# Start of a two-layer attention kernel: clears, late loads and counters placed behind the first normalised x and splits, and the first batch's key terms stored from ScalarE's queue

**Trace summary.** How to read it: one execution, slowest core, us unless ns; L and a number is a source line. 1 busy time by engine, 2 the same in 40 slices (tenths; PEclk the granted TensorE clock), 3 DMA queues, 4 the chain that set the end, 5 groups by cost and what they waited for, 6 DMA issues and landing times. The chain is left out here.

```text
span 960.3 us, 19659 instructions
## 1 busy us (share of the span) xinstructions
PE 786.6 (82%) x6789; PEld 350.1 (36%) x6789; DVE 692.3 (72%) x1214; ACT 589.9 (61%) x1161; POOL 326.4 (34%) x623
## 2 busy tenths in 40 slices
PE   1078998888998888889853269999999999999994
PEld 0034454444444454445332013333333333333332
DVE  4166766685757867575736569898999999999952
ACT  1136666565675666547652038777787778777882
POOL 3234544455455545534443011131313131313120
PEclk9579999899999999989985559999999999999997
DMA  4433402424223252401124130303030303030000
GB/s 131 105 85 90 120 24 62 117 68 122 52 75 96 62 131 68 119 16 38 32 66 108 37 73 2 74 14 75 13 74 14 74 13 74 13 74 13 3 14 12
DMA packets 51999, 58.96 MB, mean 61 GB/s; under 512 B 9062, under 2 KB 43830, under 8 KB 51894
## 3 DMA queue, kind: packets, MB, share of 16 engines
q1 hardware_dynamic: 51420, 57.31, 24.6%
q10 hardware_dynamic: 480, 0.39, 0.1%
HBM read 29.48 MB, written 27.30 MB: 59 GB/s over the span
## 5 line engine op out<-in xcount | busy, mean ns | idle before, releaser
L942 DVE TENSOR_REDUCE nm<-work 128x2 f32<-128x1024 f32 (+1 forms) x448 | 495.6, 1140 | 137.9 <-PE work L682 101.6
L844 ACT ACTIVATE E<-st 128x512 f32<-128x512 f32 (+1 forms) x864 | 442.3, 581 | 180.4 <-PE st L707 90.6
L726 PE MATMUL pv<-E,vpad 128*32 128x256 f32 x2048 | 163.7, 393 | 1.9 <-ACT E L844 0.6
L680 PE MATMUL work<-kk,qpad 98*128 98x128 bf16 (+3 forms) x512 | 125.1, 309 | 30.5 <-DMA kk<-k_scr 16.0
L672 PE MATMUL work<-kk,qpad 50*128 50x512 bf16 x512 | 118.1, 404 | 25.2 <-DVE nm L942 18.1
L707 PE MATMUL st<-qpad,kk 101*128 101x256 bf16 (+3 forms) x512 | 109.1, 311 | 30.3 <-ACT E L844 19.7
L701 PE MATMUL st<-qpad,kk 53*128 53x512 bf16 x512 | 127.3, 388 | 3.8 <-ACT E L844 1.5
L1101 POOL TENSOR_SCALAR_AFFINE_SELECT E<-E 128x512 f32<-128x512 f32 x128 | 81.3, 636 | 139.7 <-ACT E L844 139.6
L682 PE MATMUL work<-tri_sb,id 128*128 128x128 bf16 x512 | 99.8, 223 | 0.0
L735 PE MATMUL pv<-E,vpad 128*32 128x512 f32 (+3 forms) x1024 | 97.8, 456 | 1.6 <-ACT E L844 0.9
L680 PEld LDWEIGHTS work<-kk,qpad 98*128 98x128 bf16 x512 | 50.3, 100 | 108.6 <-DVE nm L942 39.9
(11 more groups left out here) (121 smaller groups left out, 822.7 us busy)
## 6 DMA issues: line engine op xcount, KB each, us to landing
q_scr<-parts SPq DMA_DIRECT2D x192, 64.0 KB, 2.0
k_scr<-parts SPq DMA_DIRECT2D x192, 64.0 KB, 2.0
qpad<-q_scr SPq DMA_DIRECT2D x64, 192.0 KB, 4.9
kk<-k_scr SPq DMA_DIRECT2D x16, 384.0 KB, 6.5
kk<-k_scr SPq DMA_DIRECT2D x32, 192.0 KB, 5.9
x_all<-x SPq DMA_DIRECT2D x8, 256.0 KB, 5.8
out<-x_all SPq DMA_DIRECT2D x8, 256.0 KB, 2.3
qpad<-mT SPq DMA_DIRECT2D x64, 6.0 KB
```

The costliest lines, as they stand in the source:

```text
L680: mm = nc.tensor.matmul(o, qpad[0:MAX_ROW, par, c, h, i * 128:(i + 1) * 128], kk[0:MAX_ROW, par, p * S:p * S + keys], start=True, stop=False)
L726: mm = nc.tensor.matmul(pv[32 * h:32 * h + VW, cut], vpad[:, par, kb, 4 * c + h, :], E[:, kb, h, cut], start=(kb == 0 and step.use == 0), ...
L844: nc.scalar.activation(E[:, kb, heads[0]:heads[-1] + 1, 0:queries], src, ACT.Exp, scale=SCALE).then_inc(g["exp_done"], 1)
L942: nc.vector.tensor_reduce(dst, src, AX.X, ALU.max, negate=True).then_inc(g["max_done"], 1)
```

**Starting point.**

| | before |
|---|---|
| median of 3 runs | 956.88 us |
| profiled execution | 962.06 us, span 960.3 us |
| busy, share of the span | PE 82%, DVE 72%, ACT 61%, POOL 34% |
| granted TensorE clock, mean | 0.927 |
| first work of p1's block | 13.94 us |
| first scores | 50.22 us |

**Task.**

```python
x = x + _layernorm(_L0_attn_ref(_layernorm(x), Wq, bq, Wk, bk, Wv, bv, Wo, bo))
x = x + _layernorm(_L0_ffn_ref(_layernorm(x), g_info, W_qkv, W_proj, b_proj))

# _L0_attn_ref: x is 8 x 512 x 128
q, k, v = split(x @ Wq.T + bq), split(x @ Wk.T + bk), split(x @ Wv.T + bv)
scores = einsum('bhqd,bhkd->bhqk', q, k) / sqrt(HEAD_DIM)
attn = softmax(where(tril, scores, NEG))
out = einsum('bhqk,bhkd->bhqd', attn, v) @ Wo.T + bo

# _L0_ffn_ref: q, k, v of all tokens; sim = mean cosine of q with g_info[0], scaled to 0..1
pos = sim > 0.9
# tokens of each class attend to the 5 register keys and the keys of their own class
```

**Change tried.** In the opening block SyncE issues only five loads and waits for two of them (x of batch 0, and `near_sb`); the other three are waited for where they are used. ScalarE raises the counters of p1 there; VectorE only casts the identity, GpSimd only fills `mhalf`. The late loads are issued by SyncE at the start of p1's block, and SyncE raises the counters of p2 between its stores and the first load of `qpad`. VectorE clears `qpad` in two halves at the step "tok" of batch 0, ahead of its read of v. GpSimd sets `kk`'s rows at "xn1" and clears `vpad` at "lay". Batch 0's twelve key stores leave from ScalarE's queue, behind its last split; batch 0's query stores, and all stores of the other batches, stay on SyncE's.

```diff
-                loads = [x_load(0), (near_sb[:], near), (rows_sb..., rows...), x_load(1), (tri_sb[:], tri)]
-                for dst, src in loads:
+                for dst, src in [x_load(0), (near_sb[:], near)]:
                     sp.dma_start(dst, src).then_inc(loaded, 16)
-                for dst, src in [(far_sb[:], far), (reg_sb[:], reg_tables)] + [x_load(b) for b in range(2, B)]:
-                    sp.dma_start(dst, src).then_inc(loaded_late, 16)
-                for name in SIGNALS:
-                    sp.sem_inc(signal["p1_" + name], START)
-                sp.wait_ge(loaded, 16 * len(loads))
+                for dst, src in [(rows_sb..., rows...), x_load(1), (tri_sb[:], tri)]:
+                    sp.dma_start(dst, src).then_inc(loaded_next, 16)
+                sp.wait_ge(loaded, 32)
...
             def _(act):
                 for name in SIGNALS:
-                    act.sem_inc(signal["p2_" + name], START)
+                    act.sem_inc(signal["p1_" + name], START)
...
             def _(dve):
-                nc.vector.memset(qpad[:], 0.0).then_inc(cleared, 1)
-                dve.wait_ge(loaded, 16 * 5)
+                dve.wait_ge(loaded, 32)
                 nc.vector.tensor_copy(id16[:], id32).then_inc(cleared, 1)
...
             def _(pool):
-                nc.gpsimd.memset(kk[MASK_ROW:ROWS].bitcast(U32), 0x3f803f80).then_inc(k_ones, 1)
-                pool.wait_ge(k_ones, 1)
                 nc.gpsimd.memset(mhalf[:], -0.5).then_inc(halves, 1)
-                nc.gpsimd.memset(vpad[:], 0.0).then_inc(v_zero, 1)
-                pool.wait_ge(v_zero, 1)
-                nc.gpsimd.memset(vpad[:, :, :, :, HD:HD + 1]..., 1.0).then_inc(cleared, 1)
+        def clear_queries():
+            for par in range(2):
+                nc.vector.memset(qpad[:, par], 0.0).then_inc(cleared, 1)
+        def clear_keys(pool):
+            nc.gpsimd.memset(kk[MASK_ROW:ROWS].bitcast(U32), 0x3f803f80).then_inc(k_ones, 1)
+            pool.wait_ge(k_ones, 1)
+        def clear_values(pool):
+            nc.gpsimd.memset(vpad[:], 0.0).then_inc(v_zero, 1)
+            pool.wait_ge(v_zero, 1)
+            nc.gpsimd.memset(vpad[:, :, :, :, HD:HD + 1]..., 1.0).then_inc(v_zero, 1)
+            pool.wait_ge(v_zero, 2)
+        def begin_late_loads(sp):
+            for dst, src in [(far_sb[:], far), (reg_sb[:], reg_tables)] + [(x_all[:, b]..., x[b]...) for b in range(2, B)]:
+                sp.dma_start(dst, src).then_inc(loaded_late, 16)
+        def start_second(sp):
+            for name in SIGNALS:
+                sp.sem_inc(signal["p2_" + name], START)
...
+        def store_terms(eng, causal, batch, s, p, there):
+            for t in TERMS_OF[s][p]:
+                for j in range(2):
+                    eng.dma_start((q_scr, k_scr)[s][causal][batch, j, t, :, :],
+                                  parts[64 * j:64 * (j + 1), s, p, :]).then_inc(there, 16)
...
# ScalarE, behind its cast of parts at split1 and split4
+                                if causal and part is ahead and batch == 0 and s == 1:
+                                    act.wait_ge(g["qk_read"], up("qk_read", step))
+                                    act.wait_ge(g[name], thru(name, step))
+                                    apart(act)
+                                    for n in range(2):
+                                        store_terms(act, True, 0, 1, STORED_AT[n], g["stored1"])
+                            elif kind == "split5" and causal and part is ahead and batch == 0:
+                                act.wait_ge(g["part_done1"], thru("part_done1", step))
+                                apart(act)
+                                store_terms(act, True, 0, 1, STORED_AT[2], g["stored1"])
...
# VectorE
+                            if kind == "tok" and causal and part is ahead and step.batch == 0:
+                                clear_queries()
+                                dve.wait_ge(loaded_next, 48)
...
# GpSimd, at lay and at xn1
+                                if causal and part is ahead:
+                                    for name in ("part_done0", "part_done1"):
+                                        pool.wait_ge(g[name], up(name, step))
+                                        apart(pool)
+                                    clear_values(pool)
...
+                            elif kind == "xn1" and causal and part is ahead and step.batch == 0:
+                                pool.wait_ge(g["pow_done"], up("pow_done", step))
+                                pool.wait_ge(g["xn_ready"], thru("xn_ready", step))
+                                clear_keys(pool)
...
# SyncE
+                    if causal:
+                        begin_late_loads(sp)
...
+                            if kind in ("split3", "split4", "split5") and causal and part is ahead and batch == 0:
+                                continue
                             if kind == "load":
...
                                 if causal:
+                                    if part is ahead:
+                                        start_second(sp)
+                                        sp.wait_ge(cleared, 3)
                                     for name in ("stored0", "stored1"):
```

**Estimate beforehand.** The prediction took a serial chain before the first scores as what delays the kernel. Cutting the opening block and the stores gave 956.9 - 7.5 - 4.8 = 944.6, rounded to 945 us, range 940 to 951.

**Outcome.** Change in run time: -1.2%.

| | before | after |
|---|---|---|
| median, 14 runs each, us | 961.95 (955.38 to 968.76) | 950.27 (938.43 to 954.64) |
| ratio, 95% interval | | 0.9879 (0.985 to 0.9907) |
| profiled execution, us | 962.06, span 960.3 | 954.39, span 952.7 |
| granted TensorE clock of that execution | 0.927 | 0.921 |
| first work of p1's block, us | 13.94 | 4.85 |

The kernel became 1.2% faster: 961.95 x 0.0121 = 11.6 us, with 8.9 to 14.4 by the interval. The profiled execution of the change is one of the slower of its 14 and has the lowest mean granted clock of them (0.921), so the ratio and not the difference of the two spans (7.6 us) tells what the change is worth.

The account below looks back on a forecast made before the run.

Parts of the forecast that it names:

- The opening block: Before p1's block: without SyncE's counters and VectorE's clear, p1 starts at 6 to 7 us instead of 13.94, 7.5 us gained.
- ScalarE's counters: In the opening block: by SyncE's 3 to 3.5 us for its counters, these end near 6 us.
- The stores: Batch 0's stores before the first scores: split over two queues, the loads start near 38 instead of 42.76, 4.8 us gained.
- The forecast's fear: Batch 0's stores: two queues share the same DMA engines, so stores land later; part of the case ending about 957 or above.
- The work moved in: Clears behind the opening block cost little: `qpad` 6.9 us in a gap, `kk` 3.5 in idle time, `vpad` delays batch 1's x 4.
- Every microsecond cut moves the rest of the kernel forward: From the chain before the first scores onward: each cut carries through whole, as nothing later is tied to absolute time.
- a lower granted clock: After the start: it swallows part of the shift; part of the case where little is left, about 957 us or above.
- the gain is over 1%: Whole kernel: faster by over 1%, chance 0.68; within 1% had 0.29 and slower 0.03.

**Why the prediction was right, and where one step was not.**

The main cause: before the first scores the kernel is one chain of issues, counters and waits, in which no attention runs, and the change cuts it in two places. The block in which the inputs are loaded ends at 4.85 us instead of 13.94, and the first batch's twelve key stores are issued beside the twelve query stores instead of in one row with them, which brings the load of `qpad` forward by another 4.9 us. The first scores come at 35.52 us instead of 50.22, and the kernel took 0.9879 (0.985 to 0.9907) of the time before, 11.6 us less. Each cut alone gave about half: with the short opening block but all stores on SyncE the ratio was 0.9944 (0.9908 to 0.998), with the kernel before and only the key stores moved to ScalarE 0.9943 (0.9912 to 0.9974).

- **The opening block, forecast at 7.5 us, gave 9.1.** The mechanism was right and the size was off. The forecast let ScalarE's counters end the block near 6 us; in fact the cast of the identity, which waited for `near_sb` until 4.34 us, came last, and p1 began at 4.85, 0.28 us behind the cast's end. With the clears put back, p1 began at the same 0.28 us behind that cast, so ScalarE's counters bounded neither. Neither mover is enough alone. With the clears put back, VectorE ended the block and p1 began at 9.82; with SyncE's late loads and counters put back and the clears left late, p1 began at 13.36, 3.68 us behind SyncE's last load issue as in the kernel before. The clears were hidden behind SyncE, and only count once SyncE's work is gone.
- **The stores, forecast at 4.8 us, gave 4.9** (14.0 us at the load, less the 9.1 of the block), and 4.5 in the kernel before with only the key stores moved. 24 issues of 64 KB cost about 0.64 us each, one behind the other, and a store lands in 2.0 to 2.1 us from one queue or two. The forecast's fear, that stores land later when two queues share the DMA engines, didn't come true. The Trainium skill states the rule behind this in "DMA: Bandwidth & Descriptors", section "Issuing engines are not separate DMA queues": DMAs of several engines run on the same 16 DMA engines, and starting them on several saves only the time to initiate them. The trace agrees on what is saved: the issues overlap, and the time to landing stays. The rule adds that this time is usually small beside the DMA; here the measurement differs, as twelve issues in a row took 7.7 us, 0.64 each, and one store 2.1 from issue to landing.
- **The work moved in was free, as forecast, though not as neatly.** `qpad`'s clear came in two halves 0.8 us apart (10.41 and 14.68 us) and ended at 18.15, when v had been ready since 15.8; v was read 2.3 us late, off the path. The forecast gave this clear of 6.9 us a gap of only 6.5 (18.7 to 25.2), so by its own numbers it didn't quite fit. `vpad`'s clear held batch 1's x back by the 4 us forecast: it was normalised 22.0 us behind the block's start instead of 17.9. From the block's start to the first scores it took 30.7 us with all clears inside and 30.8 with them outside. The second phase's 55 counters on SyncE were free only because the keys had left for ScalarE: with all stores on SyncE the load stood 4.03 us behind the last store instead of 1.53. So the change's two halves help each other a little: alone they brought the load forward by 6.6 and 4.5 us, together by 14.0.
- **"Every microsecond cut moves the rest of the kernel forward" is the step that failed.** The forecast named the way it could fail, a lower granted clock that swallows part of the shift, but put nothing for it in the sum. The profiled executions are 14.7 us apart at the first scores, 13.3 at batch 1's loads and 7.6 at the end: from the first scores on the change took 917.2 us at a mean clock of 0.93, the kernel before 910.1 at 0.94. After the first scores the granted clock stayed at its lower level a little longer, as the windows below show. In the second phase two further falls of the clock, which the profiled execution of the kernel before didn't have, took about 2.4 us each. Over all runs 11.6 us are left (8.9 to 14.4). That this meets the forecast sum of 12.3 us (7.5 and 4.8) is in part luck, two misses against each other: a first term 1.6 us too small, and a carry taken as whole. The forecast time of 945 us was 5 us too low, as it started from 956.88 us, the median of 3 runs, and 14 runs gave 961.95; the 950.27 measured lie just inside the range of 940 to 951. That the gain is over 1%, which was given a chance of 0.68, is likely but not settled, as the interval ends at 0.9907.

The windows of the kernel before, behind its first scores at 50.22 us (the number in front of the last two is the granted clock):

```profile
54.00:56.00 2.00, 2.00 (x10) 0.99 (x9) 0.97 (x2) 1.19 (x3) 0.00 (x0) 0.82 0.00 0
...
64.00:66.00 2.00, 1.19 (x7) 0.89 (x8) 1.57 (x3) 1.10 (x2) 1.21 (x2) 0.74 0.31 77
66.00:68.00 2.00, 2.00 (x12) 0.97 (x11) 1.68 (x2) 0.00 (x0) 0.46 (x1) 0.50 0.40 105
68.00:70.00 2.00, 1.65 (x10) 0.63 (x9) 1.97 (x5) 1.35 (x3) 1.03 (x6) 0.91 0.39 98
```

and of the change, behind its first scores at 35.52 us:

```profile
41.00:43.00 2.00, 2.00 (x16) 1.56 (x15) 0.91 (x1) 1.30 (x2) 0.27 (x1) 0.83 0.00 0
...
49.00:51.00 2.00, 2.00 (x14) 1.28 (x12) 0.64 (x1) 0.34 (x1) 1.63 (x2) 0.50 0.38 98
51.00:53.00 2.00, 1.53 (x10) 0.91 (x9) 1.47 (x3) 0.75 (x2) 1.16 (x1) 0.50 0.25 62
53.00:55.00 2.00, 2.00 (x11) 1.16 (x10) 1.68 (x2) 0.00 (x0) 0.00 (x0) 0.50 0.34 88
55.00:57.00 2.00, 1.66 (x10) 0.60 (x7) 1.97 (x6) 1.42 (x3) 1.08 (x6) 0.92 0.42 107
```

The clock rises to 2.4 GHz about 4.5 us behind the first scores before, and about 6 behind them after; then it falls to 1.2 GHz again, for some 3 us before and some 7 after. What is open: whether the change makes such falls likelier, or whether the two profiled executions merely drew different ones. The falls in the second phase were seen once or twice in the profile of each of the four variants and not in that of the kernel before, which is too few to tell. The mean clocks don't settle it either: the median is 0.928 over the 14 runs of the change and 0.930 over the 23 runs of the kernel before that have clocks on record, and the two sets don't belong to one comparison.

**What to carry to other kernels.**

Look at what stands before the first useful matmul as a chain of its own, and ask of each engine when it would be ready: a block that ends with a barrier costs its latest engine, so moving the work of the second latest alone brings nothing (the clears here, with SyncE's work left in place), and moving both brings 9.1 us. Many DMA issues in a row on one queue are work like any other, here 0.64 us each. A second queue that is idle at that time takes over a part: 24 issues spanned 15.5 us from one queue and 10.7 from two, as ScalarE begins its stores 3.1 us later, behind its last split. The transfers didn't fill the DMA engines here (busy 0.65 of the time with two queues issuing), and what happens when they do no run shows. Read a gain at the place where it arises in the trace, and its worth at the end from many runs, since runs of this one kernel whose granted clocks differed by 0.017 ended 16 us apart, more than the whole change.

**What the runs showed of the hardware that wasn't expected.**

- Raising counters one by one is not free: behind SyncE's last late load (ends at 9.68 us) its 55 counters and the barrier took until 13.36, 3.7 us, or at most 0.07 us each.
- Issuing is as dear on ScalarE's queue as on SyncE's: twelve 64 KB stores took 7.68 and 7.80 us side by side, and 7.72 and 7.81 in the kernel before with only the keys moved. ScalarE computes nothing meanwhile: in that last kernel its copy of batch 1's `xT` began at 36.80 us, behind the last store's issue (36.69), though the matmul in front of it had ended at 34.43.
- Runs of one kernel scatter with the granted clock, a line through the 14 runs of the change falling by about 7 us per 0.01: among 14 runs of the same kernel, 938.43 us at 0.942 and 954.64 us at 0.925 are 16 us apart, with the change itself worth 11.6.
